# First attention: transposes of scaled probabilities on two engines, interleaved merges, and scatter and gather inside a table decode

### What is the reference?

```python
x = x + L0_xattn(layernorm(x), ctx, ctx, gamma)     # 8 heads of 64 rows, D x L layout
x = x + L0_ffn(layernorm(x), ...)                   # MoE: 8 experts, top 2, LoRA on all weights
x = x + L1_xattn(layernorm(x), ctx, Wq, ...)        # 16 heads, quantised q, k, v and probabilities
x = x + L1_ffn(layernorm(x), lut, gate_idx, up_idx, down_idx)

def L0_xattn(q, k, v, gamma):
    qk = jnp.einsum('bhdq,bhdl->bhql', qh, kh) * scale
    sm = jax.nn.softmax(qk, axis=-1)
    return gamma * jnp.einsum('bhql,bhdl->bhdq', sm, vh).reshape(B, Dv, Lq)

# MoE: out(e) = silu(x Wg) * (x Wu) Wd with W = W + 2 * (lora_B @ lora_A), combined over the top 2

def L1_ffn(x, lut, gate_idx, up_idx, down_idx):     # INTER = 1376, a table of 16 values
    h = silu(x @ lut[gate_idx].T) * (x @ lut[up_idx].T)
    return h @ lut[down_idx].T
```

### What was edited?

The probabilities themselves are scaled, head 0 by ScalarE and head 1 by VectorE, and then turned by TensorE's plain transpose against an identity. The merges go through the experts 0, 2, 4, 6, 1, 3, 5, 7 for each weight tile c, so that neighbours read different 32-row groups of the LoRA operands; before, all tiles of one expert came first. The scatter is issued inside the decode of tile 4, ahead of its lookup j=10, in place of ahead of tile 6. The gather is issued inside tile 9, ahead of j=1, in place of ahead of tile 11.

```diff
+MERGES = [(2 * (n % 4) + (n // 4) % 2, n // 8) for n in range(E * WPARTS)]
...
                 for j in range(LUT):
+                    if between and j == between[0]:
+                        between[1]()
...
-            for n in range(11):
-                if n == 6:
-                    sort_tokens()
-                decode(n // WPARTS, n % WPARTS, n == 0, n)
-            results_in()
-            for n in range(11, 3 * WPARTS):
-                decode(n // WPARTS, n % WPARTS, False, n)
+            between = {4: (10, sort_tokens), 9: (1, results_in)}
+            for n in range(3 * WPARTS):
+                decode(n // WPARTS, n % WPARTS, n == 0, n, between.get(n))
...
             def turn0(m):
-                pe.wait_ge(S["rdg_ready"], m + 1)
+                pe.wait_ge(S["p_ready0"], m + 1)
+                pe.wait_ge(S["p_ready1"], m + 1)
...
-                        r = nc.tensor.matmul(bank(4 + h)[:, lc * P:(lc + 1) * P], pr[:, m % 2, h, lc * P:(lc + 1) * P], rdg[:, m % 2, h],
-                                             start=True, stop=True)
+                        r = nc.tensor.transpose(bank(4 + h)[:, lc * P:(lc + 1) * P], pr[:, m % 2, h, lc * P:(lc + 1) * P], idf[:])
...
-            for n in range(E * WPARTS):
-                e, c = n // WPARTS, n % WPARTS
+            for n, (e, c) in enumerate(MERGES):
                 rows = slice(2 * R * (e // 2), 2 * R * (e // 2) + 2 * R)
...
+            def scaled0(m):
+                act.wait_ge(S["r_ready"], m + 1)
+                nc.scalar.activation(pr[:, m % 2, 0], pr[:, m % 2, 0], ACT.Copy, scale=rsm[:, m % 2, 0:1]).then_inc(S["p_ready0"], 1)
...
                 if m + 1 < 4 * NT:
                     exp0(m + 1)
+                scaled0(m)
                 turned0(m)
...
                 dve.wait_ge(S["r_ready"], m + 1)
-                if m >= 2:
-                    dve.wait_ge(S["pt_done"], m - 1)
-                for h in range(2):
-                    r = nc.vector.tensor_scalar(rdg[:, m % 2, h], idf[:], rsm[:, m % 2, h:h + 1], None, ALU.mult)
-                r.then_inc(S["rdg_ready"], 1)
+                nc.vector.tensor_scalar(pr[:, m % 2, 1], pr[:, m % 2, 1], rsm[:, m % 2, 1:2], None, ALU.mult).then_inc(S["p_ready1"], 1)
```

More of the change, by code:

```diff
@@ L126, in build @@
             rsm = sb(s, "rsm", [P, 2, 2], F32)
-            rdg = sb(s, "rdg", [P, 2, 2, P], F32)
             PT = sb(s, "PT", [P, 2, 2, DC, D], F32)
@@ L230, in build @@
             "dve_own pool_own sqrt_in sqrt_done "
-            "q_ready s_ready nmax_ready exp_done r_ready rdg_ready pt_done pt_a pt_b pv0_done o0_used stats0 "
+            "q_ready s_ready nmax_ready exp_done r_ready p_ready0 p_ready1 pt_done pt_a pt_b pv0_done o0_used stats0 "
             "xn_ready xt_done xt_out router_in gW_ready gmerge lg_done rt_e rexp chosen counted slots_ready owners_ready "
@@ L465, in _, with look_up @@
             per = 2 * LUT - 1
-            def look_up(k, n):
+            def look_up(k, n, between=None):
                 gp.wait_ge(S["ix_in"], 16 * k + 16)
@@ L476, in look_up, with decode @@
                         ch.link(nc.gpsimd.tensor_tensor(dec[:, 0:n], dec[:, 0:n], pick[:, j % 2, 0:n], ALU.add))
-            def decode(g, c, first, k):
+            def decode(g, c, first, k, between=None):
                 gp.dma_start(ix[:], a["idx"][bass.ds(g, 1), :, c].rearrange("o p n -> p (o n)")).then_inc(S["ix_in"], 16)
@@ L482, in decode @@
                     gp.wait_ge(S["w1_saved"], 16 * k)
-                look_up(k, D)
+                look_up(k, D, between)
                 gp.dma_start(w1_d[bass.ds(g, 1), :, c].rearrange("o p n -> p (o n)"), dec[:]).then_inc(S["w1_saved"], 16)
@@ L1359, in _ @@
             dve.wait_ge(S["w_in"], 32 * E)
-            for n in range(E * WPARTS):
+            for n, (e, c) in enumerate(MERGES):
                 dve.wait_ge(S["merge_done"], n + 1)
-                nc.vector.scalar_tensor_tensor(out=WM[:, n // WPARTS, n % WPARTS], in0=bank((2, 3, 6, 7)[n % 4]), scalar=2.0,
-                                               in1=WM[:, n // WPARTS, n % WPARTS], op0=ALU.mult, op1=ALU.add).then_inc(S["merged"], 1)
+                nc.vector.scalar_tensor_tensor(out=WM[:, e, c], in0=bank((2, 3, 6, 7)[n % 4]), scalar=2.0,
+                                               in1=WM[:, e, c], op0=ALU.mult, op1=ALU.add).then_inc(S["merged"], 1)
             def hidden0(j):
```

### What does the profiler show before the change?

How to read it: one execution, slowest core, us unless ns; L and a number is a source line. 1 busy time by engine, 2 the same in 40 slices (tenths; PEclk the granted TensorE clock), 3 DMA queues, 4 the chain that set the end, 5 groups by cost and what they waited for, 6 DMA issues and landing times.

```text
span 2306.8 us, 40844 instructions
## 1 busy us (share of the span) xinstructions
PE 1928.9 (84%) x14598; PEld 1298.0 (56%) x14598; DVE 1608.9 (70%) x2831; ACT 1061.4 (46%) x1622; POOL 1808.0 (78%) x1167
## 2 busy tenths in 40 slices
PE   5999979799995446465888888888888899999997
PEld 3555573344444335343566656555665667777775
DVE  6877745222227899898999999999999684343333
ACT  3444420011112111113999999999999622111120
POOL 6877788788888588888888888888788888888700
PEclk9999955699997767677999999999999899999998
DMA  3443410422224622102001100110011010101001
GB/s 105 135 152 119 147 36 35 148 95 92 91 83 130 167 58 59 44 25 55 27 27 41 30 18 27 41 30 27 28 41 41 11 36 11 37 28 37 10 12 73
DMA packets 91129, 138.86 MB, mean 60 GB/s; under 512 B 42720, under 2 KB 44784, under 8 KB 90176
## 3 DMA queue, kind: packets, MB, share of 16 engines
q1 hardware_dynamic: 80576, 102.57, 14.4%
q0 software_dynamic: 10368, 33.83, 4.6%
HBM read 84.34 MB, written 49.94 MB: 58 GB/s over the span
## 4 chain that ended last, share of the span: by engine, by line
DVE 41%; PE 19%; issue 3%; ACT 1%; DMA 0%; DVEq 0%; POOL 0%; SPq 0%; ACTq 0%
DVE sc L1581 26%; PE PS L273 6%; PE PS L275 6%; PE PS L274 6%; DVE pt L1594 2%; DVE ki L1422 1%; DVE ksc L1417 1%; DVE kf L1433 1%; DVE vii L1498 1%; DVE HL L1266 1%; DVE ksc L1418 1%; DVE ksc L1421 1%; PE PS L855 1%; DVE kd L1441 1%; PE PS L844 1%
## 5 line engine op out<-in xcount | busy, mean ns | idle before, releaser
L474 POOL TENSOR_SCALAR pick<-ix,lut 128x512 f32<-128x512 int32 (+1 forms) x495 | 996.1, 2012 | 104.0 <-POOL dec L476 97.3
L476 POOL TENSOR_TENSOR dec<-dec,pick 128x512 f32<-128x512 f32 (+1 forms) x495 | 638.2, 1289 | 91.9 <-POOL pick L474 91.9
L1581 DVE TENSOR_SCALAR_CACHE_REDUCE sc<-PS,nsq 128x1024 f32<-128x1024 f32 x512 | 634.7, 1277 | 4.3 <-PE PS L844 3.8
L1089 ACT ACTIVATE ei<-sc,nb 128x2048 int16<-128x2048 f32 x256 | 523.5, 2045 | 15.9 <-DVE nb L1586 14.2
L844 PE MATMUL PS<-KS,QS 96*128 96x512 bf16 x1024 | 312.6, 388 | 84.8 <-DVE sc L1581 65.4
L855 PEld LDWEIGHTS PS<-idb,ei 128*128 128x128 bf16 x4096 | 245.3, 98 | 103.2 <-ACT ei L1089 42.4
L855 PE MATMUL PS<-idb,ei 128*128 128x128 bf16 x4096 | 274.9, 220 | 17.3 <-ACT pt L1097 15.7
L1097 ACT COPY pt<-PS 128x512 int32<-128x512 int32 x448 | 250.3, 621 | 1.0 <-PE PS L855 1.0
L868 PEld LDWEIGHTS PS<-VK,pt 128*128 128x128 f16 x4096 | 140.3, 96 | 60.2 <-issue 0.4
L972 ACT COPY xT<-PS 128x512 f32<-128x512 f32 x39 | 22.8, 586 | 302.8 <-PE PS L696 302.8
L474 POOL TENSOR_SCALAR dec<-ix,lut 128x512 f32<-128x512 int32 (+1 forms) x33 | 67.7, 2052 | 115.8 <-DMA ix<-in_idx 101.9
(11 more groups left out here) (213 smaller groups left out, 3183.8 us busy)
## 6 DMA issues: line engine op xcount, KB each, us to landing
xs_scratch<-WM SPq DMA_DIRECT2D x39, 256.0 KB, 3.7
xs<-xs_scratch SPq DMA_DIRECT2D x39, 256.0 KB, 2.8
ys_scratch<-ys SPq DMA_DIRECT2D x39, 256.0 KB, 2.0
WM<-in_gup SPq DMA_DIRECT2D x8, 1024.0 KB, 7.2
ix<-in_idx POOLq DMA_DIRECT2D x30, 256.0 KB, 3.3
w_scratch<-dec POOLq DMA_DIRECT2D x30, 256.0 KB, 2.4
WR<-w_scratch SPq DMA_DIRECT2D x5, 1536.0 KB, 6.4
kt_scratch<-kts SPq DMA_DIRECT2D x48, 128.0 KB, 2.1
```

Source lines behind the costliest of these rows:

```text
L474: ch.link(nc.gpsimd.tensor_scalar(dst, ix[:, 0:n], float(j), lut[:, j:j + 1], ALU.is_equal, ALU.mult))
L476: ch.link(nc.gpsimd.tensor_tensor(dec[:, 0:n], dec[:, 0:n], pick[:, j % 2, 0:n], ALU.add))
L1089: nc.scalar.activation(ei[:, k % 2], sc[:, k % 4], ACT.Exp, bias=nb[:, k % 4:k % 4 + 1], scale=-1.0, accum_out=es[:, par, q:q + 1]).then_i ...
L1581: nc.vector.tensor_scalar(sc[:, k % 4, half * 1024:(half + 1) * 1024], score_slot(half), nsq[:, par, q:q + 1], FMAX, ALU.mult, ALU.min, ac ...
```

### What were the times without the change?

| what | value |
|---|---|
| median of 3 runs | 2311.36 us (2311.03 to 2313.59) |
| the profiled execution | 2308.32 us, span 2306.8 us, mean granted TensorE clock 0.913 |
| PE busy | 1928.9 us, 84% |
| DVE busy | 1608.9 us, 70% |
| ACT busy | 1061.4 us, 46% |
| POOL busy | 1808.0 us, 78% |
| from 115 to 173 us (first attention) | PE 58.00 of 58 us, DVE 44.32, ACT 27.78, POOL 46.34 |
| from 346 to 404 us (router, merges) | PE 54.09 of 58 us at a granted clock of 0.50, DVE 32.43 |
| 48 merges: DVE `WM<-PS,WM` | 32.3 us busy, 34.9 us idle before them, waiting for PE |

### Faster or slower?

The edit hardly moved the run time (+0.35%).

The changed kernel takes 2315.65 us (median of 20 runs, 2313.03 to 2322.75) where the kernel before, measured again beside it, takes 2307.77 us (20 runs). The ratio is 1.0035, with a 95% interval of 1.0027 to 1.0044: slower by 0.35%. The profiled spans are 2313.8 and 2306.8 us.

The account below looks back on a forecast made before the run. TensorE bounds the attention where the change acts first, then POOL becomes the limit: 2306.8 - 31 + 50 = 2326 us of span, plus some us for an idle TensorE and span against time, gives 2329 us, range 2302 to 2345.

Parts of the forecast that it names:

- Attention shortened by a loop over ScalarE: Attention: copy, two exponentials, scaling and transposes close a loop of about 3.75 us a step for 4.05, saving roughly 19 us.
- Router quicker while GpSimd stands: Router: VectorE's work somewhat quicker with POOL standing still, slots ready near 330 us in place of 357.5.
- Merges paced by VectorE: Merges: paced by VectorE in place of TensorE, 48 x 0.72 = 35 us, ending ahead of the scatter.
- The expert slots and all behind them earlier by some 60 us: Behind the scatter, which starts at 330 in place of 394 us: expert slots and all behind could start some 60 us earlier.
- GpSimd late by some 50 us at its end: Weight decode: POOL stands 21 us for slots and about 47 us, before 17, for the combination; together about 50 us later.
- The end: MLP's last part: slips behind the tail tile's load, 31 us of slack against 50 us of lateness, span 2326 us.
- The way to the other side: Shorter attention loop and early VectorE combination: POOL loses under 25 us, kernel about 2300 us; chance of over 0.2% faster 0.17.

### Why was the prediction right in direction and wrong in size?

**The main cause of the measured outcome** is that the earlier scatter and gather make GpSimd stand still, while the decode of the last MLP's weights, which it alone does, becomes what the end follows. It stood 32.7 us for the slots and 41.7 us for the combination, 74.4 us together, 17.5 us before. The last tail tile was therefore loaded at 2239.0 us, 47.1 us later than before. In the kernel before, the weights of the tail group, the last and smaller group of the MLP, were in place some 31 us before ScalarE asked for them, so the last part of the MLP began 16.2 us late; that part was 9.2 us shorter than before, and the span grew by 7.0 us, from 2306.8 to 2313.8 us. The 72.2 us by which the MLP started earlier didn't reach the end. With the gather alone one tile later the 41.7 us vanished and the span fell to 2273.1 us, with both transfers near the time their inputs are ready to 2253.6 us, 2.2% under the kernel before. There the last tail tile was loaded at 2197.8 and 2178.5 us; in these three kernels each end lies 74.8 to 75.3 us behind its load.

**Attention shortened by a loop over ScalarE: right.** I had a step of 3.75 us for 4.05, from the copy, two exponentials, the scaling and eight transposes (the four terms as I gave them add up to 3.8). It takes 3.72 us; the scaling took 0.73 us for my 0.6, the transposes 1.09 for 1.2. From the 8th of the 64 steps to the last the stage was 17.5 us shorter, but the first seven took 2.1 us longer. The router starts 16.4 us earlier (its first matrix product at 278.76 in place of 295.15 us), for my 19. TensorE is no longer the limit of the stage: 49.35 us busy of 58 (from 115 to 173 us).

**Router quicker while GpSimd stands: right, but small.** The slots came at 335.8 us, 21.5 us earlier, for my 330. From VectorE's first copy of the router to the slots it took 14.1 us (321.89 to 335.96) in place of 19.4 (338.10 to 357.52). The rows show which GpSimd instruction matters. The cast that makes the slots took 0.18 us with GpSimd still. With the transfers put back in their old places it took 1.28 us, beside one of GpSimd's additions, and ended with it:

```profile
338.71 1.26 POOL L478 TENSOR_TENSOR dec<-dec,pick 128x512 f32<-128x512 f32 x1 [0.18 <-POOL pick L476]
338.73 1.28 DVE L1358 CAST slot<-rm 128x32 int32<-128x32 f32 x1
```

In the kernel before the same cast lay beside one of GpSimd's compares and took 0.18 us:

```profile
356.02 2.13 POOL L474 TENSOR_SCALAR pick<-ix,lut 128x512 f32<-128x512 int32 x1 [0.21 <-POOL dec L476]
...
357.34 0.18 DVE L1356 CAST slot<-rm 128x32 int32<-128x32 f32 x1
```

The Trainium skill, SBUF — State Buffer, section "SBUF: two separate sides", says that GpSimd and some VectorE operations take a shared port pair in turn, each for its whole instruction. The cast beside the addition agrees with that; the cast beside the compare, 0.18 us, doesn't, and here the measurement decides.

**Merges paced by VectorE: right.** All 48 took 34 us (335.9 to 369.8) in place of 67, both at a granted clock of 0.50 (1.2 GHz), so the gain isn't the clock's. The kernel before still did them one by one within a row group. The stretch of the merges, before and then in the changed kernel (stretch, its length, busy us of PE, PEld, DVE, ACT, POOL, then the granted clock, the DMA share and GB/s):

```profile
357.00:424.00 67.00, 65.72 (x88) 26.56 (x88) 32.06 (x50) 0.00 (x0) 55.36 (x45) 0.50 0.25 94
...
336.00:370.00 34.00, 32.40 (x88) 21.80 (x88) 29.74 (x48) 0.00 (x0) 25.84 (x27) 0.50 0.52 199
```

With their old order alone put back the kernel took 2338.42 us. The Trainium skill, TensorEngine Tiling (Array Packing), section "Overview", gives up to four times the rate for a contraction of 32 rows or less. Here the factor is 2.0: VectorE, 29.7 us busy of 34, then sets most of the pace, and TensorE's weight loads waited 12.9 us for it.

**The expert slots and all behind them earlier by some 60 us: right, a little short.** The first product of the expert slots came 58.0 us earlier (382.9 in place of 440.9 us), the combination 66.6 us and the MLP's first rounding 72.2 us. Where the later 14 us come from was not tried.

**GpSimd late by some 50 us at its end: right in the sum, partly by luck.** The tail tile's load moved by 47.1 us. I had 21 us of standing for the slots and 30 us more than before for the combination (47 for 17). They measured 32.7 and 24.2 us (41.7 for 17.5), 56.9 together. The first was too low, as GpSimd came 5.2 us earlier and the slots 6 us later than I had them; the second was too high. That earlier arrival took 5.2 us off again, and 4.6 us more were won in a place that no run shows; neither was in my sum.

**The end: here the prediction failed.** I took the time from the rounding of the tail group to the end as fixed and let it slip as a whole: 2306.8 - 31 + 50 = 2326 us of span. To this I added 3 us for an idle TensorE and for the difference between span and time. The rounding did come at 2242.5 us, 16.2 us late, for my 19. But from there to the end it took 71.3 us, not the 80.5 of before (2306.8 - 2226.3). Split at the first silu of the tail group (the same columns), before and then in the changed kernel:

```profile
2226.30:2259.10 32.80, 31.43 (x136) 24.35 (x134) 14.64 (x18) 5.22 (x6) 0.00 (x0) 1.00 0.00 0
2259.10:2306.80 47.70, 34.90 (x120) 24.35 (x120) 16.00 (x24) 4.84 (x8) 0.00 (x0) 0.83 0.24 88
...
2242.50:2270.30 27.80, 16.87 (x60) 12.61 (x60) 11.37 (x13) 4.95 (x5) 0.00 (x0) 0.69 0.00 1
2270.30:2313.80 43.50, 30.46 (x120) 21.24 (x120) 15.96 (x24) 4.84 (x8) 0.00 (x0) 0.93 0.26 97
```

Two things made it 9.2 us shorter. In the first part, 5.0 us shorter, TensorE had fewer products left (60 for 136): while ScalarE stood it had gone on with those that need no new hidden values, until it waited 79.8 us for an addition of VectorE, and the idle time that followed cost less than that gave back. In the second part, 4.2 us shorter, both kernels do the same 120 products; the granted clock was 0.93 in place of 0.83, and TensorE was busy 30.5 us with them in place of 34.9. I had neither. The shorter remainder isn't a matter of a long wait: it was 72.0 us as well in the two kernels with later transfers, where ScalarE waited 22.3 and 18.8 us in place of 87.6.

So the span grew by 16.2 - 9.2 = 7.0 us, and I forecast 19. Of the 12 us of difference 9.2 are this term and 2.8 the lateness. The time, 2315.65 us, lies in the range of 2302 to 2345, but the slowing was 0.35% and not the 0.8% that I forecast.

That this last term depends on what stands in order behind the late load was tried. With the rounding moved behind the last hidden values on both engines, but ahead of VectorE's additions, nothing was gained (2314.36 us): TensorE waited 72.1 us for one of these additions. With it moved behind the additions as well the kernel took 2303.32 us, and the remainder was 64.7 us.

**The way to the other side** that I gave, GpSimd losing under 25 us, didn't come; it lost 47.1 us.

What stays open: GpSimd reaches the same lookup of tile 4 some 5 us earlier than before (it begins to stand for the slots at 303.6 us; before, the instruction ahead of this lookup ended at 308.8 us). In the first 300 us its waits for index loads fell from 27.6 to 19.3 us; why they did was not tried. Nor does any run show why the granted clock stayed higher in the changed kernel's tail group.

### What carries over to other kernels?

Before a wait is moved forward into an engine that does long independent work, compare two times for it: when the engine gets there and when its input is ready. A transfer that starts as early as possible helps its consumers, but each microsecond that the issuing engine stands is taken from its own work, and the slack of that work shrinks from both sides: by the standing, and by all that the rest of the kernel gains. Here a slack of 31 us (the tail group's weights landed at about 2195 us and were asked for at 2226.3) met 47 us of lateness and 72 us of gain: 47 + 72 - 31 = 88, and ScalarE waited 87.6 us.

When a late input is what ends last, don't shift the old remainder as a block: list what the other engines can still do while it is awaited, and which additions or copies stand in order behind it. Compare the granted clock of the remainder as well: here the same 120 products took 4.2 us less at 0.93 than at 0.83.

### What did the runs show of the hardware?

- After 80 us without work TensorE started at a granted clock of 0.50 and did products of 512 columns every 0.43 us, in place of 0.23 us. In the changed kernel it started at 2253.4 us and the clock stood at 1.00 from 2262 to 2300 us.
- With the rounding moved behind VectorE's additions, where TensorE had finished all of group 4 ahead of the load, the clock was between 0.70 and 0.84 from 2246 to 2303 us. A part of what the better order gave was lost to this: the last silus of the tail group came 13.6 us apart, 10.6 us in the changed kernel and 12.2 us in the kernel before. What decides this was not tried.
- Four row groups of 32 rows in turn doubled the rate of the merges at the same clock of 0.50, as far as VectorE could follow.
- Short VectorE instructions of the router were held up until the end of GpSimd's additions of two 128x512 tiles, and hardly beside its compares. In the kernel before two instructions of 128x128 took 1.23 and 1.11 us beside an addition; beside a compare such ones took 0.29 us, and one 0.53 us.
